# An attention stage by row groups of 32, and another order of work in a projection stage

**Profiler page.** How to read it: one execution, slowest core, us unless ns; L and a number is a source line. 1 busy time by engine, 2 the same in 40 slices (tenths; PEclk the granted TensorE clock), 3 DMA queues, 4 the chain that set the end, 5 groups by cost and what they waited for, 6 DMA issues and landing times. The chain is left out here.

```text
span 992.3 us, 18964 instructions
## 1 busy us (share of the span) xinstructions
PE 672.6 (68%) x6868; PEld 513.2 (52%) x6876; DVE 632.5 (64%) x1684; ACT 340.2 (34%) x768; POOL 365.1 (37%) x483
## 2 busy tenths in 40 slices
PE   1487687787765365789999987074697723596674
PEld 1165565565542354577777766052575522264453
DVE  3674366666649665477777763657546647794785
ACT  1627111112112044556676632121124412452331
POOL 1540333333331144545554417445606630030231
PEclk9787557657756777699999999556889975788896
DMA  2000000000000030021000205174375432000000
GB/s 51 1 1 0 1 3 3 2 3 2 3 5 8 11 64 5 1 84 35 12 5 8 70 29 169 58 130 109 94 188 160 134 114 55 0 1 1 5 21 16
DMA packets 66286, 41.23 MB, mean 42 GB/s; under 512 B 11888, under 2 KB 64192, under 8 KB 66208
## 3 DMA queue, kind: packets, MB, share of 16 engines
q1 hardware_dynamic: 62432, 32.43, 13.5%
q0 software_dynamic: 3776, 7.78, 2.2%
HBM read 26.72 MB, written 13.47 MB: 40 GB/s over the span
## 5 line engine op out<-in xcount | busy, mean ns | idle before, releaser
L1656 ACT ACTIVATE l1a_weights<-l1a_score,l1a_low_top 128x128 f32<-128x128 f32 (+1 forms) x256 | 90.2, 425 | 38.3 <-DVE l1a_low_top L1688 36.0
L1688 DVE TENSOR_REDUCE l1a_low_top<-l1a_score 128x2 f32<-128x512 f32 (+1 forms) x96 | 66.1, 689 | 53.3 <-PE l1a_score L1565 32.9
L1520 POOL TENSOR_TENSOR l1a_q_of<-l1a_q_rows,l_quad_of 128x1024 fp32r<-128x1024 f32 x32 | 59.8, 1893 | 37.7 <-ACT l1a_q_rows L1645 37.7
L1711 DVE COPY l1a_weightsT<-l1a_flip 128x512 f32<-128x512 f32 x96 | 65.4, 681 | 0.7 <-PE l1a_flip L1600 0.7
L1562 PE MATMUL l1a_score<-l1a_k_rows,l1a_q_of 128*128 128x128 f32 (+1 forms) x256 | 53.2, 313 | 17.9 <-ACT l1a_weights L1656 10.3
L1200 POOL DMA_INDIRECT l_done<-l2e_done,l2r_rows x47 | 44.9, 954 | 43.9 <-DVE l2e_done L2403 43.3
L1600 PE MATMUL l1a_flip<-eye,l1a_weights 128*128 128x128 f32 x384 | 59.1, 278 | 0.8 <-ACT l1a_weights L1656 0.2
L1562 PEld LDWEIGHTS l1a_score<-l1a_k_rows,l1a_q_of 128*128 128x128 f32 x256 | 38.4, 201 | 32.9 <-ACT l1a_weights L1656 20.5
L1600 PEld LDWEIGHTS l1a_flip<-eye,l1a_weights 128*128 128x128 f32 x384 | 47.2, 144 | 3.1 <-issue 0.8
L794 POOL TENSOR_TENSOR l0s_shared<-l0s_own,l0s_grown 128x512 f32<-128x512 f32 x16 | 17.2, 1073 | 81.0 <-ACT l0s_grown L784 81.0
L1183 POOL DMA_INDIRECT l_rows<-l2r_sent,l2r_slot x32 | 30.9, 965 | 28.8 <-DVE l2r_slot L1167 16.3
(11 more groups left out here) (525 smaller groups left out, 1961.2 us busy)
## 6 DMA issues: line engine op xcount, KB each, us to landing
l2e_wgu<-in_l_wgu SPq DMA_DIRECT2D x47, 128.0 KB, 2.1
l1e_w<-in_l_w SPq DMA_DIRECT2D x46, 128.0 KB, 2.4
l_rows<-l2r_rows SPq DMA_DIRECT2D x1, 3055.0 KB, 18.7
l2e_wd<-in_l_wd SPq DMA_DIRECT2D x47, 64.0 KB, 2.1
l2r_rows<-l_rows SPq DMA_DIRECT2D x3, 780.0 KB, 7.4
l2e_mixed<-l_done SPq DMA_DIRECT2D x8, 256.0 KB, 4.6
l_rows<-l1r_rows SPq DMA_DIRECT2D x1, 1483.5 KB, 10.9
l1r_rows<-l_rows SPq DMA_DIRECT2D x3, 387.0 KB, 4.9
```

What stands on the lines that cost most here:

```text
L1520: nc.gpsimd.tensor_tensor(q_of[i][:, 4 * g:4 * g + 4, :], rep(q_rows[:, g, :], 1, 4), rep(lat.quad_of[:, 0, 0:4], 2, L), ALU.mult).then_in ...
L1656: last = nc.scalar.activation(weights[s % 2][:, n * width:(n + 1) * width], score[s % 2][:, n * width:(n + 1) * width], ACT.Exp, bias=low_ ...
L1688: nc.vector.tensor_reduce(low_top[:, s % 2, 0:len(heads)], score[s % 2][:, :].rearrange("p (h k) -> p h k", k=key_tiles * P), AX.X, ALU.ma ...
L1711: nc.vector.tensor_copy(weightsT[s % 4][:, :], flip[s % 2][:, :]).then_inc(moved, 1)
```

**Starting point.**

| | us |
|---|---|
| median of three runs (990.14 to 997.05) | 994.48 |
| the profiled execution's own time | 994.04 |
| span of the profile | 992.3 |
| PE busy in the span | 672.6 (68%) |
| DVE busy | 632.5 (64%) |
| ACT busy | 340.2 (34%) |
| POOL busy | 365.1 (37%) |

**Computes.**

```python
q = l2norm(jax.nn.silu(short_conv(hidden_states @ Wq.T, cq)).reshape(b, l, H, HD))
k = l2norm(jax.nn.silu(short_conv(hidden_states @ Wk.T, ck)).reshape(b, l, H, HD))
v = jax.nn.silu(short_conv(hidden_states @ Wv.T, cv)).reshape(b, l, H, HD)
```

```python
scores = jnp.einsum('bhqd,bhkd->bhqk', q, k) * scale
causal = jnp.triu(jnp.full((t, t), -jnp.inf, dtype=scores.dtype), k=1)
attn = jax.nn.softmax(scores + causal, axis=-1)
ctx = jnp.einsum('bhqk,bhkd->bhqd', attn, v_c)
```

**Patch.** In the projection V is convolved ahead of the normalising of K and Q and shares banks with K; ScalarE reads the rates out of PSUM, and the turning of keys is put between the halves of Q's norms. The sum of the values' halves is made chunk by chunk in the scan. The attention is written anew. Queries are no longer masked: a head's scores are matmuls over its 32 rows alone. They are made twice, once by queries (for the maxima alone, five groups of four heads ahead) and once by keys, with a matmul that subtracts the maxima, so that the exponentials come out as the sums need them and nothing is transposed. A group is four heads in two halves, and the sums of a group come behind the second half of the next group's scores. Loops over batches are written out. The diff, cut; the functions that it replaces are in the listing above:

```diff
-        bank_of = {K: near, Q: far, V: far}
+        bank_of = {K: near, Q: far, V: near}
...
-                pool.wait_ge(v_kept, SETS)
-                nc.gpsimd.tensor_tensor(fast.v_own[:, :, :, :], fast.v_toks[:, :, :, 0:OWN], fast.v_toks[:, :, :, OWN:P], ALU.add)
...
                 project(Q)
+                pe.wait_ge(convolved[K], BANKS)
+                project(V)
                 pe.wait_ge(norms_drawn, 1)
+                pe.wait_ge(convolved[Q], BANKS)
                 sum_squares(0)
...
-                scatter_norms(0)
-                pe.wait_ge(convolved[Q], BANKS)
-                project(V)
-                pe.wait_ge(normed, 2)
+                sum_squares(1)
+                scatter_norms(0, 0)
+                scatter_norms(0, 1)
+                scatter_norms(1, 0)
                 pe.wait_ge(fast.cleared, 2)
-                pe.wait_ge(rates_kept, 2)
-                for s in range(SETS):
-                    if s >= 2:
-                        pe.wait_ge(k_kept, s - 1)
-                    turn_set(K, near[:, 2 + s % 2, :], s).then_inc(k_turned, 1)
-                sum_squares(1)
-                scatter_norms(1)
+                pe.wait_ge(convolved[V], BANKS)
+                turn_keys(range(4))
+                scatter_norms(1, 1)
+                turn_keys(range(4, SETS))
...
                 tap(K)
+                act.wait_ge(rates_made, 1)
+                nc.scalar.copy(soft[:, 0].rearrange("p r l -> p (r l)"), far[:, 0, :]).then_inc(rates_read, 1)
+                tap(Q)
                 act.wait_ge(rate_in, 1)
                 nc.scalar.activation(soft[:, 1], soft[:, 1], ACT.Exp).then_inc(rate_soft, 1)
                 act.wait_ge(rate_soft, 1)
                 nc.scalar.activation(soft[:, 1], soft[:, 1], ACT.Ln, bias=1.0).then_inc(rate_soft, 1)
-                tap(Q)
+                tap(V)
                 silu(0, K)
+                silu(1, Q)
                 root(0)
                 act.wait_ge(rates_moved, 1)
-                tap(V)
-                silu(1, Q)
...
+                root(1)
+                bend_values(0)
+                bend_values(1)
...
-                dve.wait_ge(rates_made, 1)
-                raw_rates = far[:, 0, :].rearrange("p (r l) -> p r l", r=2)
-                nc.vector.tensor_scalar_add(soft[:, 0], raw_rates, BASE_LR).then_inc(rates_read, 1)
+                convolve(K)
                 dve.wait_ge(rates_read, 1)
+                order.then(nc.vector.tensor_scalar_add(soft[:, 0], soft[:, 0], BASE_LR))
                 order.mark(nc.vector.tensor_scalar_max(soft[:, 2], soft[:, 0], 0.0))
                 nc.vector.scalar_tensor_tensor(soft[:, 1], soft[:, 0], -1.0, soft[:, 0], ALU.mult, ALU.min).then_inc(rate_in, 1)
-                convolve(K)
+                convolve(Q)
                 dve.wait_ge(rate_soft, 2)
                 order.settle()
                 nc.vector.tensor_tensor(rates[:, :, :], soft[:, 1], soft[:, 2], ALU.add).then_inc(rates_ready, 1)
-                convolve(Q)
+                convolve(V)
                 invert(0)
                 normalise(0, K)
-                convolve(V)
                 invert(1)
                 normalise(1, Q)
 
...
                 for c in range(NCK):
+                    order.then(nc.gpsimd.tensor_tensor(v_own[:, :, :], fast.v_toks[:, c, :, 0:OWN], fast.v_toks[:, c, :, OWN:P], ALU.add))
                     pool.wait_ge(ready["own"], c + 1)
                     nc.gpsimd.tensor_tensor(outer[c % 2][:, :, :, :], rep(own[c % 2][:, 0, :, :], 3, HD),
-                                            rep(fast.v_own[:, c, :, :].rearrange("p g (h d) -> p (g h) d", d=HD), 2, DI), ALU.mult).then_inc(outer_ready, 1)
+                                            rep(v_own[:, :, :].rearrange("p g (h d) -> p (g h) d", d=HD), 2, DI), ALU.mult).then_inc(outer_ready, 1)
...
+        q_rows, k_rows = ([sb(f"{n}{i}", [P, 4, L], F32R) for i in range(RING)] for n in ("q_rows", "k_rows"))
+        weights = [sb(f"weights{i}", [P, 2, WIDE]) for i in range(4)]
+        tops = [sb(f"tops{i}", [P, H, 3]) for i in range(2)]
+        by_query, by_key = ps("by_query", [P, 2, CH]), ps("by_key", [P, 4, CH])
+        ctx_ps, side = ps("ctx_ps", [P, CH]), ps("side", [P, CH])
...
+                def of_queries(k, s):
+
+                    b, g = divmod(k, 4)
+                    q, kk = q_rows[b % RING], k_rows[b % RING]
+                    pe.wait_ge(topped, 2 * k + s)
+                    if g == 0 and s == 0:
+                        pe.wait_ge(rows_taken, 4 * (b + 1))
+
+                    def second(a):
+                        rows = row_tile(2 * (1 - s) + a)
+                        nc.tensor.matmul(by_query[:, a, 0:L], q[rows, g, P:L], kk[rows, g, :], start=True, stop=False, skip_group_check=True)
+
+                    def first(a):
+                        rows = row_tile(2 * (1 - s) + a)
+                        nc.tensor.matmul(by_query[:, a, L:WIDE], q[rows, g, 0:P], kk[rows, g, 0:P], start=False, stop=False, skip_group_check=True)
+
+                    def mask(a):
+                        return nc.tensor.matmul(by_query[:, a, P:WIDE], core.eye16[:, :], causal[:, 0:2, :], start=False, stop=True,
+                                                skip_group_check=True)
+
+                    return second, first, mask
+
+                def of_keys(k, s):
+                    b, g = divmod(k, 4)
+                    q, kk = q_rows[b % RING], k_rows[b % RING]
+                    if k:
+                        pe.wait_ge(exped, 2 * k + s - 1)
+                    if g == 0 and s == 0:
+                        pe.wait_ge(tops_kept, b + 1)
+
+                    def second(a):
+                        rows = row_tile(2 * s + a)
+                        nc.tensor.matmul(by_key[:, 2 * s + a, 0:P], kk[rows, g, P:L], q[rows, g, P:L], start=True, stop=False, skip_group_check=True)
+
+                    def first(a):
+                        rows = row_tile(2 * s + a)
+                        nc.tensor.matmul(by_key[:, 2 * s + a, P:WIDE], kk[rows, g, 0:P], q[rows, g, :], start=False, stop=False, skip_group_check=True)
+
+                    def lower(a):
+                        rows = row_tile(2 * s + a)
+                        nc.tensor.matmul(by_key[:, 2 * s + a, 0:WIDE], pick_top[rows, g, :], topT[b % 2][rows, :], start=False, stop=False,
+                                         skip_group_check=True)
+
+                    def mask(a):
+                        return nc.tensor.matmul(by_key[:, 2 * s + a, 0:L], causal[:, 0, :], rep(core.eye16[:, :], 1, 2), start=False, stop=True,
+                                                skip_group_check=True)
+
+                    return second, first, lower, mask
+
+                def only_queries(k, s):
+                    for write in of_queries(k, s):
+                        for a in range(2):
+                            last = write(a)
+                    last.then_inc(query_made, 1)
+
+                def step(k, s):
+                    key_second, key_first, key_lower, key_mask = of_keys(k, s)
+                    if k + AHEAD < GROUPS:
+                        query_second, query_first, query_mask = of_queries(k + AHEAD, s)
+                        for a in range(2):
+                            key_second(a)
+                            query_second(a)
+                        for a in range(2):
+                            key_first(a)
+                            query_first(a)
+                        for a in range(2):
+                            last = query_mask(a)
+                        last.then_inc(query_made, 1)
+                    else:
+                        for a in range(2):
+                            key_second(a)
+                        for a in range(2):
+                            key_first(a)
+                    for a in range(2):
+                        key_lower(a)
+                    for a in range(2):
+                        last = key_mask(a)
+                    last.then_inc(key_made, 1)
+
+                def sums(k):
+                    b, g = divmod(k, 4)
+                    pe.wait_ge(exped, 2 * k + 2)
+                    if k == 0:
+                        pe.wait_ge(route.placed, 1)
+                    else:
+                        pe.wait_ge(ctx_taken, k)
+                    if b and g == 0:
+                        pe.wait_ge(v_staged, 2 * b)
+                    for t in range(TPB):
+                        for j in range(4):
+                            w = weights[(2 * k + j // 2) % 4][:, j % 2, :]
+                            last = nc.tensor.matmul(ctx_ps[row_tile(j), t * P:L], v_of[b % 2][:, t, 4 * g + j, :],
+                                                    w[:, P:WIDE] if t == 0 else w[:, 0:P], start=t == 0, stop=t == TPB - 1, skip_group_check=True)
                     last.then_inc(summed, 1)
 
...
+                only_queries(0, 0)
+                only_queries(0, 1)
```

(205 more changed lines are left out.)

269 lines of the change are left out of this document (87 added, 182 removed).

**Predicted.** The prediction took one buffer of query scores as the new attention's limit, replacing TensorE. From 994 us it took 14 (projection) and 38 (attention: about 45 from steady batches, less the opening, some back from the last batch): 942 us, range 915 to 972.

**Effect.** Change in run time: +5.4%.

The change made the kernel slower: 1046.36 us, median of ten runs (1044.87 to 1052.72), against 994.8 us before; the ratio is 1.0535, 95% interval 1.0498 to 1.0571. The profiled execution took 1047.88 us, its span is 1046.1 us.

A forecast was written before the change was run, and what follows sets the result against it.

The forecast's parts named there:

- Projection, 14 us less: First layer's projection: 9.5 us of VectorE's waiting and the 4.5 us sum of values both go, 14 us less.
- The reciprocals' 9.5 us of idle time: Projection: VectorE's 9.5 us wait for norms before two reciprocals goes, as norms are made behind the third convolution.
- The 4.5 us sum of values: End of the projection: GpSimd's one 4.5 us instruction adding the values' halves moves into the scan, in GpSimd's expected slack.
- Row groups overlap: Second layer's attention: added scores, tops and masks in row groups of 32 were expected to overlap as the sums' column groups do.
- the new limit is one buffer of query scores, 1.75 us a half group, 14 to 15 us a batch: Attention: matmuls about 0.5 us, a maximum at most 1.03, handing over 0.2; 14 to 15 us a batch against 21.
- at most 1.03: Attention: upper limit in us for one maximum over 768 columns, taken as 689 x 1.5.
- the 45 us that the steady batches were to bring: Attention: seven steady batches at 14 to 15 us against 21 were to save about 45 us.
- the case that row groups do not overlap: Attention: without overlap, waits drop the clock to 1.2 GHz, 13 us a batch double to 26, 1,020 us; chance of slower 0.07.
- The opening, 10 to 12 us more: Attention's start: ten maxima before the first exponential, at 0.50 clock, were to cost 10 to 12 us more than before.

**Why the prediction was wrong.**

The forecast was 942 us, faster; it came to 1046.4. The main cause of the loss is that TensorE ran most of the new attention at 1.2 GHz: a steady batch took 30.7 us at a mean granted clock of 0.67, against 21.5 us at 1.00 in the old attention. How long the clock stayed down hung on the order of the matmuls. In the changed kernel that is, in a half group (two heads): 32-row scores, full-height masks, 32-row subtractions of the maxima, full-height masks. With the query masks (which add the causal mask to the scores made for the maxima) put beside the key masks (the same for the scores that are summed), and nothing else changed, the kernel took 993.7 us, a batch 21.3 us at a clock of 1.00. That is 52.7 us less (57 by the ratios to the kernel before on each chip), of the 72.8 us that the attention lost: with the old attention put back behind the new projection the kernel took 973.6 us.

Point by point:

- **Projection, 14 us less: right in sum, in part by luck.** With the projection's part alone the kernel took 973.6 us against 992.9, and the traces show 13.8 us at the start of layer 1. The reciprocals' 9.5 us of idle time fell to nothing, but VectorE's wait for the norms spread back grew by 4.8 us, and a wait of 7.6 us for the rates, which the forecast does not name, went too; the projection's last copy ends 7.9 us earlier (91.78 against 99.64 us). The 4.5 us sum of values did leave the path, as 16 pieces of 0.46 us in the scan. The scan's first 32 matmuls took 3.7 us at a clock of 1.00 instead of 7.0 at 0.50, which was not forecast, and the scan then gave some 2 us back; whether the pieces have a part in that is not shown.
- **Row groups overlap: right.** Four scores of 32 rows start within 0.01 us of each other.
- **The step that failed: that the new limit is one buffer of query scores, 1.75 us a half group, 14 to 15 us a batch.** It made VectorE's maxima the limit and let TensorE's other work vanish behind them, without a sum of that work. The loop itself was priced well: where TensorE makes query scores and little else, two maxima at full clock start 1.83 us apart, and a maximum takes 0.96 us against at most 1.03. But over the whole attention VectorE sat idle 103.6 us before its maxima, for TensorE's masks, and TensorE remained the limit. A half group's scores alone, by queries and by keys, take TensorE 1.45 us at full clock, 0.31 of them for two of the changes between 32-row and full-height matmuls. The sums and the row set-out come on top, so that with the masks together and at full clock four maxima in a row start 2.13 to 2.14 us apart; once a batch come the output projection (2.2 us) and a wait of 1.5 us while the maxima are turned. So even at full clock a batch is 21.3 us (masks together), or 23.9 at 0.93 (with the turning of the maxima moved behind the second half of a group): level with the old 21.5 or above, and none of the 45 us that the steady batches were to bring was there to be had.
- **The clock.** The forecast held full clock to be given, and the fall to 1.2 GHz only for the case that row groups do not overlap. It fell although they do. The forecast's price for that case was near, 26 us a batch and 1,020 us, measured 30.7 and 1046; as its reason did not come about, that is partly luck, and the chance of 7% was far too low. The sign was in the page before: the scan, with 32-row matmuls in plenty, is busy 6 to 8 tenths at a clock of 5 to 7 there.
- **That the clock is the cause, and not the work,** rests on three runs. Within one of them (the turning of the maxima moved) two batches with the same 215 matmuls and the same idle time of TensorE took 23.9 us at 0.93 and 31.1 us at 0.67. Two useless full-height matmuls for each half group, 1.02 us of work each time at full clock, lifted the clock from 0.67 to between 0.89 and 1.00, and the kernel took 1042.1 us, no longer than without them. And the masks together gave a clock of 0.86 to 1.00 in the first five batches, and 52.7 us.
- **The opening, 10 to 12 us more: too low.** The first exponential comes 32.5 us after the stage's start instead of 11.8, 20.7 us later, as the ten maxima start 1.8 to 2.3 us apart with TensorE mostly at 0.50, and once wait for the setting out of the next rows (the third starts 4.8 us after the second). The kernel with the masks together is still behind the one with the projection alone, by 15 us if each is taken by its ratio to the kernel before (0.9963 against 0.9811); 13.4 us of lag are there at the end of its first batch (445.6 against 432.2 us in the traces).

The Trainium skill says, in "TensorEngine Tiling (Array Packing)", section Key Properties, that changing the tiling mode drains TensorE. The traces agree that a change costs time: 0.31 us less for two changes fewer, about 0.15 us each at full clock. That direct cost is the smaller part: over eight half groups 0.31 us make 2.5 us a batch, and with the masks together a batch fell by 9.4 us, from 30.7 to 21.3. The Trainium skill's "TensorE: Matmul & The Clock Gate", section HAM oscillation, puts a low clock down to idle gaps between matmuls. One wait, of 1.5 us for the turned maxima, does end about 1 us ahead of the fall (496.6 and 497.8 us in the batch shown). But in the stretch at 0.50 the records show no gap, busy 4.00 of 4.00 us, and with the masks together the same wait stands in batches whose clock stayed at 1.00; there the measurement decides.

What stays open: how much of the clock's fall comes from the changes of shape themselves and how much from the low height of the matmuls between them. Neither alone accounts for it. With nothing but the transposing of a batch's maxima moved, and the half groups as they were, four of the first six batches ran at 0.86 to 0.93, the others at 0.67 and 0.58 (1022.2 us). The kernel with two useless full-height matmuls has no fewer changes of shape in a half group, and ran at 0.89 to 1.00. Fillers of 32 rows, meant to stream as long as those two, left the clock at 0.63 in some batches and let it be 0.94 in others (1104.5 us). A version with all scores at full height was not run.

**What to carry to other kernels.**

Small matmuls in row groups overlap, but each step from row groups to full height or back cost TensorE about 0.15 us here; sort the matmuls of a step by shape before counting columns. When a stage is rewritten, price it at both levels of the clock, and take the likely one from a stage of the same kernel that already uses such matmuls. A single buffer between two engines is only the limit if the rest of the work fits behind it; add up all that the busiest engine does in a period first.

**What the runs showed of the hardware.**

- TensorE can be busy in every recorded microsecond (20.00 of 20.00 us, from 498 to 518 us of the changed kernel) and stay at 1.2 GHz, while with the masks together it is busy 17.65 of 21.27 us and stays at 2.4 GHz. In this stage a busy share in the records did not tell the clock.
- Work that nobody needs can be free: 128 extra float32 matmuls of full height, some 65 us at full clock, left the kernel's time within 4 us, because the clock rose.
- A float32 matmul of 128x256 took 0.51 us at full clock in the fillers (1.02 us for two), where the expectations had put 0.21.
